# A selective scan on one core: one scan input in sixteen moved from VectorE to ScalarE, and the sums cut in thirds

**Profiler page.** How to read it: one execution, slowest core, us unless ns; L and a number is a source line. 1 busy time by engine, 2 the same in 40 slices (tenths; PEclk the granted TensorE clock), 3 DMA queues, 4 the chain that set the end, 5 groups by cost and what they waited for, 6 DMA issues and landing times.

```text
span 1911.2 us, 17753 instructions
## 1 busy us (share of the span) xinstructions
PE 1562.1 (82%) x5004; PEld 776.5 (41%) x5005; DVE 1459.1 (76%) x1570; ACT 1082.1 (57%) x1960; POOL 1309.4 (69%) x501
## 2 busy tenths in 40 slices
PE   5866888887878877986687888888787759999997
PEld 2323433443433434532343443343343335555554
DVE  6588999998999998657999999999996752332332
ACT  3777777776777754377777777777774211111110
POOL 1458999998999991135899999999997122222221
PEclk9877999999999998886899999999999869999999
DMA  3184435326434321228342542443433560111110
GB/s 119 49 304 164 129 109 171 130 96 210 130 102 142 102 90 43 75 79 305 142 130 98 175 134 97 134 140 102 131 106 99 198 258 30 46 46 47 50 50 14
DMA packets 107360, 228.15 MB, mean 119 GB/s; under 512 B 18302, under 2 KB 31137, under 8 KB 103440
## 3 DMA queue, kind: packets, MB, share of 16 engines
q1 hardware_dynamic: 102160, 213.02, 33.7%
q0 software_dynamic: 5120, 14.21, 2.4%
HBM read 184.13 MB, written 44.60 MB: 120 GB/s over the span
## 4 chain that ended last, share of the span: by engine, by line
PE 45%; DVE 21%; POOL 16%; issue 11%; ACT 4%; DMA 1%; SPq 0%; DVEq 0%; POOLq 0%; ACTq 0%
DVE arena L922 14%; POOL arena L473 14%; PE psum L1223 12%; PE psum L1366 10%; PE psum L1385 5%; PE psum L1147 3%; PE psum L1197 3%; DVE arena L898 2%; PE psum L1249 2%; POOL arena L458 2%; PE psum L1294 1%; PE psum L1313 1%; PE psum L1236 1%; PE psum L1159 1%; PE psum L1376 1%
## 5 line engine op out<-in xcount | busy, mean ns | idle before, releaser
L473 POOL TENSOR_TENSOR arena<-arena 128x1536 f32<-128x1536 f32 x256 | 878.2, 3453 | 35.6 <-ACT arena L708 21.6
L1223 PE MATMUL psum<-arena,ident 128*128 128x512 f32 x1536 | 716.6, 617 | 68.4 <-POOL arena L473 68.3
L922 DVE TENSOR_TENSOR_SCAN arena<-psum,arena 128x512 f32<-128x512 f32 x528 | 614.5, 1227 | 0.0
L699 ACT ACTIVATE psum<-arena 128x512 f32<-128x512 f32 x528 | 363.3, 690 | 266.8 <-DVE arena L922 257.5
L1223 PEld LDWEIGHTS psum<-arena,ident 128*128 128x128 f32 x1536 | 295.0, 199 | 455.1 <-issue 325.5
L922 DVE TENSOR_TENSOR_SCAN arena<-arena,psum 128x512 f32<-128x512 f32 x240 | 282.3, 1230 | 38.4 <-PE psum L1249 35.2
L1249 PE MATMUL psum<-ident,arena 128*128 128x128 f32 x960 | 154.3, 294 | 153.0 <-DVE arena L922 152.9
L676 ACT ACTIVATE arena<-arena 128x192 f32<-128x192 f32 x640 | 234.6, 440 | 0.0
L458 POOL TENSOR_TENSOR arena<-arena 128x1536 f32<-128x1536 f32 x64 | 220.6, 3447 | 4.0 <-issue 4.0
L898 DVE TENSOR_TENSOR arena<-psum,arena 128x1536 f32<-128x1536 f32 x112 | 193.8, 1730 | 21.8 <-ACT psum L684 12.2
L1366 PE MATMUL psum<-arena 128*128 x480 | 202.8, 559 | 0.0
(11 more groups left out here) (160 smaller groups left out, 1474.3 us busy)
## 6 DMA issues: line engine op xcount, KB each, us to landing
arena<-bc_dram SPq DMA_DIRECT2D x864, 128.0 KB, 3.0
step_dram<-arena SPq DMA_DIRECT2D x16, 1536.0 KB, 8.0
arena<-step_dram SPq DMA_DIRECT2D x32, 768.0 KB, 7.8
arena<-in_x SPq DMA_DIRECT2D x8, 1536.0 KB, 9.2
arena<-in_w SPq DMA_DIRECT2D x6, 1876.0 KB, 10.8
t_dram<-arena SPq DMA_DIRECT2D x16, 386.0 KB, 4.0
arena<-in_w SPq DMA_DIRECT2D x4, 1536.0 KB, 12.9
z_dram<-arena SPq DMA_DIRECT2D x2, 1536.0 KB, 5.2
```

The source lines that it names most:

```text
L473: g.tensor_tensor(x, x, Cs[c % C_RING][:, None, :].to_broadcast([P, CG, HALF]), ALU.mult)\
L699: a.activation(dA[e % 2], steps[g % 2][0][:, j, :], ACT.Exp, scale=A[:, KORDER[kk], j, n:n + 1]).then_inc(s_dA, 1)
L922: v.tensor_tensor_scan(x, decay, given, 0.0 if first else state[:, n, j:j + 1], ALU.mult, ALU.add).then_inc(s_scan, 1)
L1223: ins = pe.matmul(bank[j], ident[:, :], X3[c % RING][:, j, :], start=False, stop=(n == NS - 1), skip_group_check=True)
```

**Starting point.**

| what | before |
|---|---|
| time, median of 3 runs | 1914.28 us (1909.44 to 1917.96) |
| the profiled execution: time, span | 1912.97 us, 1911.2 us |
| PE busy | 1562.1 us (82%) |
| DVE busy | 1459.1 us (76%) |
| POOL busy | 1309.4 us (69%) |
| ACT busy | 1082.1 us (57%) |

**Task.**

```python
def step(h, inp):
    u_t, d_t, B_t, C_t = inp
    dA = jnp.exp(d_t[..., None] * As)
    h = h * dA + (d_t * u_t)[..., None] * B_t[:, :, None, :]
    y = jnp.einsum('bkcn,bkn->bkc', h, C_t)
    return (h, y)
...
xs = jnp.concatenate([x_hwwh, jnp.flip(x_hwwh, -1)], 1)
dts, Bs, Cs = jnp.split(x_dbl, [R, R + N], axis=2)
out_y = selective_scan(xs, dts, As, Bs, Cs, Ds.reshape(K, DI))
```

**Patch.** The order of makers in a group goes from four P, seven D and five A to four P, six D and six A: step 12 goes from P to A, step 11 from D to P. The table SCALED, which says in which step ScalarE does which of the eight multiplies for a later A step, is laid out anew, and the column of B for state 12 is copied beside that of 15. TensorE's sums are counted in thirds (one matmul of one channel block): behind the transposes of one channel block of an A step it may do one third that stands open, if that step's products are three or more steps old; ahead of an A step (n over 2) it leaves the sums of one more step open for that.

```diff
-MAKER = "PDADPDADPDADPDAA"
-BY_SCALAR = (2, 6, 10, 14, 15)
+MAKER = "PDADPDADPDAPADAA"
+BY_SCALAR = (2, 6, 10, 14, 12, 15)
 LAST_D = 13
 SCALED = {15: ((2, 0, 3),), 0: ((2, 3, 8),), 2: ((6, 0, 2),), 4: ((6, 2, 8),), 6: ((10, 0, 5),),
-          8: ((10, 5, 8), (14, 0, 3)), 10: ((14, 3, 8),), 12: ((15, 0, 6),), 13: ((15, 6, 8),)}
-LAG = 2
+          8: ((10, 5, 8), (12, 0, 3)), 10: ((12, 3, 8),), 11: ((14, 0, 2),), 12: ((14, 2, 8),),
+          13: ((15, 0, 4),), 14: ((15, 4, 8),)}
...
-                    a.activation(BT[:, PREP[i], :, :, 4], cols[:, :, :, 15], ACT.Copy).then_inc(s_bt, 1)
+                    a.activation(BT[:, PREP[i], :, :, 4:6], cols[:, :, :, 12:16:3], ACT.Copy).then_inc(s_bt, 1)
...
-                def add_up(s):
+                def add_up(piece):
+                    s, j = divmod(piece, CG)
                     n, c = s % NS, STEPS * p + s
...
-                    pe.wait_ge(s_hc, c + 1)
-                    for j in range(CG):
-                        ins = pe.matmul(bank[j], ident[:, :], X3[c % RING][:, j, :],
-                                        start=False, stop=(n == NS - 1), skip_group_check=True)
-                    ins.then_inc(s_xfree, 1)
+                        pe.wait_ge(s_hc, c + 1)
+                    ins = pe.matmul(bank[j], ident[:, :], X3[c % RING][:, j, :],
+                                    start=False, stop=(n == NS - 1), skip_group_check=True)
+                    if j == CG - 1:
+                        ins.then_inc(s_xfree, 1)
...
                 for s in range(STEPS):
                     n, g = s % NS, s // NS
+                    more = MAKER[(n + 1) % NS] == "A"
                     if MAKER[n] == "A":
-                        transpose_input(s)
-                    if not (MAKER[n] == "A" and MAKER[(n + 1) % NS] == "A"):
-                        while added <= s - LAG:
+                        for j in range(CG):
+                            transpose_input(s, j)
+                            if (j < CG - 1 or more) and added < CG * (s - 2) and added % (CG * NS):
+                                add_up(added)
+                                added += 1
+                    if not (MAKER[n] == "A" and more):
+                        behind = 3 if more and n > 2 else 2
+                        while added < CG * (s - behind + 1):
                             add_up(added)
                             added += 1
```

More of the change, by code:

```diff
@@ L1213, in open_sums @@
                         pe.matmul(bank[j], lhs, src[:, j, cs], start=True, stop=False, skip_group_check=True)
-                def add_up(s):
+                def add_up(piece):
+                    s, j = divmod(piece, CG)
                     n, c = s % NS, STEPS * p + s
[L1217 to L1220, removed]
-                    pe.wait_ge(s_hc, c + 1)
-                    for j in range(CG):
-                        ins = pe.matmul(bank[j], ident[:, :], X3[c % RING][:, j, :],
-                                        start=False, stop=(n == NS - 1), skip_group_check=True)
-                    ins.then_inc(s_xfree, 1)
+                    if j == 0:
+                        if n == 0:
+                            if s == 0:
+                                pe.wait_ge(s_bt, ND * (p + 1))
+                            open_sums(s)
+                        pe.wait_ge(s_hc, c + 1)
[3 more added lines that the diff above has]
+                        ins.then_inc(s_xfree, 1)
                 pe.wait_ge(s_delta, CG * ND * (p + 1))
@@ L1238, in transpose_du, with transpose_input @@
                     ins.then_inc(s_duTps, 1)
-                def transpose_input(s):
+                def transpose_input(s, j):
                     c = STEPS * p + s
[L1242 to L1251, removed]
+                    index, e = inputs_before(c, "A"), CG * c + j
+                    if j == 0:
+                        pe.wait_ge(s_scaled, 2 * LB * (index + 1))
+                    pe.wait_ge(s_scan, e - 1)
+                    for k in range(LB):
+                        at = (j * LB + k) * P
+                        ins = pe.transpose(dA[e % 2][:, k * P:(k + 1) * P], scaled[index % 2][:, at:at + P],
+                                           ident[:, :])
+                    ins.then_inc(s_inT, 1)
                 transpose_du(0)
@@ L1264, in _ @@
                         transpose_du(g + 1)
-                while added < STEPS:
+                while added < CG * STEPS:
                     add_up(added)
```

**Outcome.** Run time went down by 0.77%.

The kernel after takes 1898.5 us (median of 6 runs, 1893.98 to 1900.59) against 1912.62 us before: a ratio of 0.9923, 95% interval 0.9902 to 0.9944, so 0.6 to 1.0% faster. The profiled execution has a span of 1897.3 us, 13.9 us less.

What follows compares the result with a forecast made beforehand. GpSimd's work was taken as the floor of the scan, the gain being part of its idle time. 1914 us less 13 is 1901, and 1902 after a microsecond for added transposes; range 1886 to 1918 us.

Steps and rivals of the forecast that it cites:

- added transposes: In the scan, twelve more transposes, about 1.9 us of TensorE a group; a microsecond added to the forecast time.
- the floor: In the scan, GpSimd's 20 multiplies, 69.0 us a group, set the time, so VectorE's 27.7 us do not come off.
- what GpSimd idles because scans come late: In the scan, the gain is GpSimd's waiting before its multiplies: 39.6 us in all, 8.0 us in 420 us of second pair.
- VectorE running a little ahead: In the scan, VectorE, rid of 1.73 us a group (27.7 us over 16 groups), gets ahead, for 13 us gained.
- The strongest way to a slower time: Matmul between transposes delays two scans of each of 96 A steps by 0.3 us, 58 us: about 1935 us; slower 0.13.
- ScalarE's eight multiplies more: In the scan, eight added multiplies of 0.44 us, 3.5 us a group, on ScalarE, busy 99 to 105 of 140 us.
- a third of GpSimd's 39.6 us of idle time: In the scans of both pairs, the share of GpSimd's waiting before its multiplies taken as won back: 13 us.

Runs made afterwards that it cites:

- three P, seven D, six A: The kernel after with step 12's input taken from GpSimd and not from VectorE: 1903.39 us, ratio 0.9950 to the kernel before.
- eight A, copy later: The kernel after with three P, five D, eight A steps and ScalarE's copy of the transposed du at step 15: 1908.94 us, ratio 0.9976 to the kernel before.

**Why the prediction was right in time and wrong in its reason.**

The time was forecast as 1902 us, a gain of 12 us (13 us less 1 us for added transposes); it came to 1898.5 us, a gain of 14 us. The cause that was forecast is not the one at work. The main cause is TensorE's new order in the scan: with the old makers and only the sums in thirds and left open one step longer ahead of an A step, the kernel took 1899.7 us, ratio 0.9921 to the kernel before (0.9894 to 0.9948), which is the whole effect. With only the makers changed it took 1936.3 us, 1.2% slower. By stage, in one profile each, the two scans took 1132.2 us before, 1121.0 us with only TensorE's order changed, 1144.5 us with only the makers changed, and 1124.0 us with both.

- That GpSimd's 20 multiplies of 3.45 us in a group are the floor was right, and is shown once TensorE's order is mended: there one VectorE input a group cut to 8 of 512 positions, 21 us less busy, moved nothing (1899.2 against 1899.7 us), and GpSimd's products were idle for 0.2 us in 420 us. VectorE stands close behind: with one of GpSimd's inputs cut to 8 of 512 positions in the kernel after, 50 us of work less, the kernel took 1894.8 us, and its two scans 13 us less.
- The step that failed: the gain was said to be "what GpSimd idles because scans come late", won back "with VectorE running a little ahead" after one input of 1.73 us a group is off it, while TensorE's new order was counted as a risk and not as a gain. VectorE could not run ahead. With that input cut to 8 of 512 positions in the kernel before, 26 us of work less, the kernel took 1918.5 us, 0.3% more, and VectorE's waits for TensorE's transposes rose from 35.2 to 65.5 us. The scans came late where TensorE's transposes stood in its program behind a sum that waited for GpSimd's product of three steps before: GpSimd, TensorE, VectorE and GpSimd again form a ring, and the work taken from VectorE turned into its waiting.
- The strongest way to a slower time, that the matmul between the transposes would hold up two scans of each A step by 0.3 us (58 us in all), had the sign wrong. That matmul is half of the cure; in the trace with the old makers it took 0.86 us from start to start, where the 0.3 us stood on no row. The 1935 us forecast for this case are not worked out either: 58 us less the 27.7 us saved, on top of 1914 us, is 1944 us. VectorE's waits for transposes fell from 35.2 to 20.1 us (18.3 us with the old makers). Deferring the sums without these thirds gave 1919.4 us, and thirds without deferral 1912.8 us, against 1899.7 us for both together with the old makers: the deferral frees the transposes from GpSimd, and the thirds do the deferred sums in gaps in which TensorE waits for scans anyway.
- ScalarE's eight multiplies more, 3.5 us a group, were put at no cost beside its busy share (99 to 105 of 140 us). VectorE's waits for decays of A steps rose from 1.9 to 19.1 us: four multiplies for step 15 now stand ahead of the decays of step 14 in ScalarE's program, and four more, with the copy of the transposed du that stood there before, ahead of those of step 15. What this cost in the kernel after is not shown: with the copy put behind the decays these waits fell to 10.1 us and the median did not (1901.6 us). With seven A steps, GpSimd one multiply lighter, putting the copy there took the kernel from 1893.3 to 1885.2 us.
- The added transposes, about 1.9 us of TensorE in each of 16 groups, were put at 1 us in all without a reason. In TensorE's new order the new makers cost nothing that the medians show (1898.5 against 1899.7 us), in the old order 23 us.
- The size agreed by chance. The forecast took a third of GpSimd's 39.6 us of idle time; in the profiles its idle time fell by 6.5 us, and of the 13.9 us between the spans 6.4 lie in the first scan, 1.8 in the second and 5.2 behind the last product, the rest elsewhere. That last part can't be laid to the change: across the fourteen profiled kernels the same stretch took between 436.8 and 446.1 us.

**What to carry to other kernels.**

Where two engines are nearly full and a third, in program order, serves both, look at what stands ahead of the faster one's input in the third engine's program: if it is work that waits for the slower engine, load taken off the faster one only becomes waiting, and the order must be mended first. Defer that work and cut it small enough for the gaps of the engine that waits; here each of the two alone gave nothing or a loss. Then look at both full engines together: once TensorE's order was mended, work taken off VectorE gained nothing (0.5 us for 21 us less), work taken off GpSimd 4 us by the median for 50 us less, and work taken off both, with ScalarE's copy put later, 13 us against the kernel after.

**What the runs showed that was not expected.**

Outside of the scans nothing was changed, and yet the stretch between the two scans took about 192 us in some profiles and 199 us in others. Where it took longer, TensorE's clock stood for more of it at the lower of its two levels (1.2 GHz of 2.4 GHz). The kernel after between the scans, and the kernel with the old makers and only TensorE's order changed (granted clock third from the end):

```profile
706.90:898.60 191.70, 156.05 (x572) 73.49 (x571) 131.32 (x192) 106.18 (x140) 59.57 (x26) 0.84 0.37 126
```

```profile
710.40:909.10 198.70, 163.97 (x572) 77.50 (x571) 132.66 (x192) 106.68 (x141) 58.68 (x26) 0.80 0.35 121
```

The same instructions at 0.84 and at 0.80 of full speed differ by 7.0 us, half of what the change gained. By the clock record of all fourteen profiles the stretch took 190.8 to 195.1 us in ten of them, with 58 to 72 us of it at the lower level, and 198.6 to 198.8 us in the other four, with 78 us. As each kernel has one profile, it stays open whether this goes with the kernel or with the single execution, and what starts it. So single spans are compared here by stage, and the verdicts rest on medians:

| kernel | median us | span of the profile | the two scans | between them |
|---|---|---|---|---|
| before | 1912.6 | 1911.2 | 1132.2 | 191.9 |
| after | 1898.5 | 1897.3 | 1124.0 | 191.7 |
| new makers only | 1936.3 | 1923.5 | 1144.5 | 195.1 |
| TensorE's new order only | 1899.7 | 1904.6 | 1121.0 | 198.7 |
| deferral only | 1919.4 | 1915.5 | 1132.7 | 194.4 |
| thirds without deferral | 1912.8 | 1912.4 | 1137.4 | 192.8 |
| before, one VectorE input cut | 1918.5 | 1917.6 | 1137.6 | 190.8 |
| TensorE's new order, one VectorE input cut | 1899.2 | 1896.9 | 1118.1 | 198.6 |
| after, one GpSimd input cut | 1894.8 | 1893.5 | 1110.7 | 198.7 |
| three P, seven D, six A | 1903.4 | 1900.0 | 1124.8 | 190.8 |
| after, copy later | 1901.6 | 1895.2 | 1118.0 | 192.4 |
| seven A | 1893.3 | 1890.9 | 1111.5 | 191.9 |
| seven A, copy later | 1885.2 | 1884.0 | 1106.4 | 192.0 |
| eight A, copy later | 1908.9 | 1914.2 | 1134.1 | 198.7 |

A single profile can mislead by some 5 us in the scans too: thirds without deferral, equal to the kernel before in the median, took 5.2 us more there.
